# The first attention's weighted contexts, computed transposed at once

## The diff under test

The weighted contexts are computed transposed: the context rows (121x128) are stationary and the transposed probabilities (121x100) move, for each half of the channels, so that the product is already what the value product takes as stationary operand. The mixed rows, their transposes and one of the two copies are gone; the result alternates between PSUM banks 4 and 5. The value product of a batch, and with it VectorE's residual, comes one step of the pipeline earlier.

```diff
-        mix = carve(4 * W + 6 * CTX + 2 * NJ * T + 2 * D, 2, D, rows=T)
 # ScalarE
-            for i in range(NB + 4):
-                if 2 <= i < NB + 2:
+            for i in range(NB + 2):
+                if i >= 2:
                     b = i - 2
...
                     act.wait_ge(s("a_mix"), b + 1)
                     if b >= 2:
-                        act.wait_ge(s("a_mt"), b - 1)
-                    nc.scalar.activation(mix[:, b % 2, :], PB[4][0:T, 0:D], ACT.Copy).then_inc(s("a_mixsb"), 1)
-                if 3 <= i < NB + 3:
-                    b = i - 3
-                    act.wait_ge(s("a_mt"), b + 1)
-                    if b >= 2:
                         act.wait_ge(s("a_y"), b - 1)
-                    nc.scalar.activation(mixT[:, b % 2], bank3(5, KT, T), ACT.Copy).then_inc(s("a_mtsb"), 1)
+                    nc.scalar.activation(mixT[:, b % 2], bank3(4 + b % 2, KT, T), ACT.Copy).then_inc(s("a_mtsb"), 1)
 # VectorE
-            for i in range(NB + 4):
+            for i in range(NB + 3):
...
-                if i >= 4:
-                    b = i - 4
+                if i >= 3:
+                    b = i - 3
 # TensorE
-            for i in range(NB + 4):
+            for i in range(NB + 3):
...
                     pe.wait_ge(s("a_ptsb"), b + 1)
-                    if b >= 1:
-                        pe.wait_ge(s("a_mixsb"), b)
-                    for j in range(NJ):
-                        last = mm(PB[4][0:T, 0:D], pT[0:KEYS, b % 2, T * j:T * j + T], ctxN[0:KEYS, b, j, :],
-                                  j == 0, j == NJ - 1)
+                    if b >= 2:
+                        pe.wait_ge(s("a_mtsb"), b - 1)
+                    for d in range(KT):
+                        for j in range(NJ):
+                            last = mm(PB[4 + b % 2][:, T * d:T * d + T], ctxN[0:KEYS, b, j, 128 * d:128 * d + 128],
+                                      pT[0:KEYS, b % 2, T * j:T * j + T], j == 0, j == NJ - 1)
                     last.then_inc(s("a_mix"), 1)
-                if 3 <= i < NB + 3:
+                if i >= 3:
                     b = i - 3
-                    pe.wait_ge(s("a_mixsb"), b + 1)
-                    if b >= 1:
-                        pe.wait_ge(s("a_mtsb"), b)
-                    for d in range(KT):
-                        last = nc.tensor.transpose(PB[5][:, T * d:T * d + T], mix[:, b % 2, 128 * d:128 * d + 128],
-                                                   ident[0:T, 0:T])
-                    last.then_inc(s("a_mt"), 1)
-                if i >= 4:
-                    b = i - 4
                     pe.wait_ge(s("a_mtsb"), b + 1)
```

More of the change, by code:

```diff
@@ L409, in build @@
         names += ["a_fold", "a_foldsb", "a_t", "a_tsb", "a_c", "a_csb", "a_mask", "a_s", "a_max", "a_p", "a_cc", "a_ccsb", "a_pt",
-                  "a_ptsb", "a_mix", "a_mixsb", "a_mt", "a_mtsb", "a_y", "a_res"]
+                  "a_ptsb", "a_mix", "a_mtsb", "a_y", "a_res"]
         names += ["ld_ring0", "ld_ring1", "ld_ring2", "ld_down0", "ld_down1", "ld_down2", "b_zero", "lg", "b_mx", "b_sig", "b_oh", "b_pos", "b_slot",
```

## The computation

```python
def _L0_xattn_ref(query, key, value, mask, Wq, bq, Wk, bk, Wv, bv):
    Q = jnp.einsum('nkm,dm->nkd', query, Wq) + bq
    Kp = jnp.einsum('nkm,dm->nkd', key, Wk) + bk
    V = jnp.einsum('nkm,dm->nkd', value, Wv) + bv
    scores = jnp.einsum('nqd,nkd->nqk', Q, Kp) / jnp.sqrt(jnp.float32(DQ))   # DQ = 256
    scores = jnp.where(mask, jnp.float32(-1000000000.0), scores)
    w = jax.nn.softmax(scores, axis=2)
    y = jnp.einsum('nqk,nkd->nqd', w, V)
    return y

x = x + jnp.tanh(g_xattn[0]) * _L0_xattn_ref(_layernorm(x), ctx_1024, ctx_1024, mask, ...)
x = x + jnp.tanh(g_ffn[0]) * _L0_ffn_ref(_layernorm(x), ...)      # experts, top 1 of 16
```

## Baseline

| | before |
|---|---|
| median of 3 runs | 514.02 us (513.84 to 516.55) |
| the profiled execution's own time | 515.85 us |
| its span | 514.1 us |
| mean granted TensorE clock | 0.987 |
| TensorE matmul busy | 479.4 us, 93% |
| TensorE weight load busy | 322.0 us, 63% |
| VectorE busy | 262.8 us, 51% |
| ScalarE busy | 195.2 us, 38% |
| GpSimd busy | 149.6 us, 29% |
| share of TensorE in the chain that ended last | 75% |

### Its profile

How to read it: one execution, slowest core, us unless ns; L and a number is a source line. 1 busy time by engine, 2 the same in 40 slices (tenths; PEclk the granted TensorE clock), 3 DMA queues, 4 the chain that set the end, 5 groups by cost and what they waited for, 6 DMA issues and landing times.

```text
span 514.1 us, 9127 instructions
## 1 busy us (share of the span) xinstructions
PE 479.4 (93%) x3276; PEld 322.0 (63%) x3276; DVE 262.8 (51%) x653; ACT 195.2 (38%) x489; POOL 149.6 (29%) x182
## 2 busy tenths in 40 slices
PE   9989798999999889999999998889899899999991
PEld 8557564455456558888888876677667574444441
DVE  4467652122133767556759885886732226224351
ACT  1334331211113345545556666889841113100000
POOL 3231115010117205613326343330010776001142
PEclk9999999999999899999999999999998999999997
DMA  5999996589975776985534543568370253011100
GB/s 140 243 255 287 394 342 206 175 291 381 395 254 181 220 205 213 278 239 176 156 117 143 157 129 101 148 194 282 100 248 0 73 160 110 18 55 37 29 15 22
DMA packets 56873, 92.13 MB, mean 179 GB/s; under 512 B 10077, under 2 KB 44389, under 8 KB 56828
## 3 DMA queue, kind: packets, MB, share of 16 engines
q1 hardware_dynamic: 50076, 78.87, 49.8%
q0 software_dynamic: 5776, 12.13, 7.5%
q10 hardware_dynamic: 976, 0.53, 0.4%
HBM read 73.42 MB, written 18.43 MB: 179 GB/s over the span
## 4 chain that ended last, share of the span: by engine, by line
PE 75%; DVE 11%; issue 4%; ACT 3%; POOL 3%; DMA 2%; POOLq 0%; SPq 0%; ACTq 0%; DVEq 0%
PE pb L1653 69%; DVE nmx L1402 1%; DVE nmx L1458 1%; POOL xs_dram L710 1%; DMA hN<-yt_dram 1%; DVE prob L1465 1%; PE pb L1861 1%; DVE hN L1193 1%; PE pb L1663 1%; DVE x L1345 1%; PE pb L1970 1%; PE pb L1825 1%; PE pb L2103 1%; DMA xs_dram<-arena,slot 1%; DMA arena<-xs_dram 1%
## 5 line engine op out<-in xcount | busy, mean ns | idle before, releaser
L1653 PE MATMUL pb<-split 128*100 128x362 f32 (+3 forms) x352 | 83.4, 319 | 2.6 <-DVE nmx L1402 1.6
L1653 PE MATMUL pb<-ring,big 128*116 (+1 forms) x232 | 76.8, 578 | 0.0
L1402 DVE TENSOR_REDUCE nmx<-pb 100x1 f32<-100x361 f32 x128 | 62.4, 526 | 23.7 <-PE pb L1653 22.1
L1653 PEld LDWEIGHTS pb<-split 128*100 128x100 f32 (+2 forms) x352 | 58.7, 176 | 10.9 <-DVE nmx L1402 4.3
L1653 PEld LDWEIGHTS pb<-ring,big 128*116 128x116 f32 (+1 forms) x232 | 31.2, 162 | 42.0 <-issue 40.9
L1059 ACT ACTIVATE big<-pb 121x400 f32<-121x400 f32 (+1 forms) x96 | 48.2, 505 | 17.9 <-PE pb L1653 15.2
L778 POOL TENSOR_TENSOR shift<-consts,nmx 100x400 fp32r<-100x400 f32 x32 | 28.4, 887 | 71.1 <-DVE nmx L1402 68.0
L1653 PE MATMUL pb<-big,arena 121*32 121x100 f32 (+3 forms) x1072 | 40.9, 258 | 1.4 <-ACT arena L892 1.2
L1653 PE MATMUL pb<-hT,wgu 128*128 128x400 f32 (+1 forms) x112 | 33.9, 439 | 3.2 <-ACT tT L992 1.4
L1653 PEld LDWEIGHTS pb<-big,arena 121*32 121x32 f32 (+3 forms) x1072 | 29.2, 112 | 11.8 <-issue 3.2
L1653 PE MATMUL pb<-shift 100*121 100x400 f32 (+1 forms) x96 | 34.3, 358 | 0.1
(11 more groups left out here) (285 smaller groups left out, 831.9 us busy)
## 6 DMA issues: line engine op xcount, KB each, us to landing
ring<-in_L_ffn_gate_up_proj SPq DMA_DIRECT2D x12, 1024.0 KB, 10.1
split<-kx_dram SPq DMA_DIRECT2D x16, 724.0 KB, 5.5
ring<-in_L_ffn_down_proj SPq DMA_DIRECT2D x12, 512.0 KB, 7.8
kx_dram<-split POOLq DMA_DIRECT2D x16, 362.0 KB, 4.3
ctxbuf<-in_L_ffn_gate_up_proj SPq DMA_DIRECT2D x4, 1024.0 KB, 8.8
ring<-in_L_ffn_W_experts SPq DMA_DIRECT2D x4, 1024.0 KB, 10.2
ctxbuf<-in_ctxT SPq DMA_DIRECT2D x10, 361.0 KB
split<-qx_dram SPq DMA_DIRECT2D x32, 100.0 KB, 2.5
```

Of the source, the lines that this page charges most:

```text
L1402: nc.vector.tensor_reduce(nmx[:, t % 4, q:q + 1], PB[SB[n % 3]][0:T, 0:CTX], AX.X, ALU.max, negate=True) \
L1653: return nc.tensor.matmul(o, l, r, start=start, stop=stop)
```

## Measured

Run time went down by 0.65%.

Over 20 executions of each kernel, run beside each other, the changed kernel has a median of 512.0 us and the kernel before 515.3 us. The ratio is 0.9935 (95% interval 0.9915 to 0.9955): about 3.3 us faster, with 2.3 to 4.4 us in the interval. The prediction was 511.7 us, 2.3 us less than the 514.0 us known then. Executions more than 1.5% above the fastest of their kernel are left out of the ratios and of the median clocks.

What follows compares the result with a forecast made beforehand. The prediction took TensorE to set the pace in the first attention, with the gain in its drain. Its sum was 514.0 - 2.6 (drain) + 0.3 (scatter meeting weight loads) = 511.7 us, range 510.2 to 513.6 us.

Steps and rivals of the forecast that it cites:

- The drain's gain: End of the first attention: value product one step earlier, one step gone, normalised rows near 60.6, 2.6 us earlier.
- The counter-case: Attention steps: loads cannot run ahead, 0.19 us a record, step grows 0.8 us, about 518 us; slower-by-over-0.5% chance 0.07.
- The steady part: Attention steps before the last softmax: 0.12 us a step saved, mostly used up by the value product moved into the fourth step.
- passed on: Stage after the normalised rows: passes the drain's gain on, less 0.3 us where the scatter meets weight loads in flight.
- the forecast's bands: Whole kernel: faster by over 0.5% chance 0.41, within 0.5% 0.52, slower by over 0.5% 0.07.

## Afterwards

### Why the prediction was right

**The main cause of the measured outcome is the order.** The value product of a batch, and the residual behind it, come one step of the pipeline earlier, so the batches drain with one step less. With the old product kept, its copy and its transposes too, and only the order changed (the transposes of the mixed rows behind the scores), the kernel was 2.3 us faster than before (ratio 0.9955, 0.9924 to 0.9987); the whole change was 3.3 us faster (0.9935). From the last scores to the end of the six normalised rows that the next stage waits for, the kernel before took 14.58 us, the changed kernel 11.76 us in two profiles, and the old product in the new order 11.74 us. Of these 2.8 us, 2.3 us are statistics of the six batches on VectorE and GpSimd, which the rows had to wait for and which are now done before the last residual. The prediction said that a step "with its waits on copies and residual" goes and let the rows follow the residual at once; it did not name these statistics.

**The drain's gain was sized right.** The prediction laid the same pieces in the new order: from the start of batch 6's weighted contexts to the end of the rows 8.6 us instead of 11.25 us, 2.6 us less. Both profiles of the changed kernel have 8.70 us. Another 0.3 us, between the last scores and those weighted contexts, it did not count.

**The new form is worth little, as predicted.** The prediction let the weight load set the pitch: twelve records with 128 stationary columns at 0.11 us, 1.33 us instead of 1.28 us, less 0.17 us of transposes. The trace has 1.31 us, 0.109 us a record, though only 100 columns move. The prediction's 0.11 us came from sixteen records in 1.87 us, which is 0.117 us each; start to start they are 0.112 us apart (the first at 12.41 us, the next product at 14.21 us). The Trainium skill, page "TensorE: Matmul & The Clock Gate", section "LDWEIGHTS (loading the stationary operand)", gives the load as the number of stationary columns divided by 1.2 in ns, so an estimate of 107 ns for 128 columns. The distance from record to record in the trace agrees with it; the duration that the trace gives a load, 0.19 us, does not. The counter-case, that each record would cost its full load of 0.19 us, did not come, because the loads overlap. With the new form alone in the old order the stretch from the first weighted contexts to the end of the rows was 1.1 us shorter; on top of the new order it saves 0.14 to 0.46 us (30.25 us against 30.11 and 29.79 us in the two profiles). In the kernel's time the form's part is not clear of noise, as the intervals of 0.9955 and 0.9935 overlap.

**The steady part came out near nothing, as argued.** The prediction said that the earlier value product would mostly use up the savings of the steps before the last scores. That part is 0.2 us shorter than before in one profile of the changed kernel and 0.1 us longer in the other, whose clock was below full at its start. With the old product in the new order the extra value product of 0.86 us costs 0.3 us, because it falls for the most part into time in which TensorE waited at the start of the pipeline.

**More than passed on.** The prediction took off 0.3 us for transfers meeting each other behind the rows. That loss did not come: from the end of the rows to the expert stage's first gathered rows the kernel before takes 27.4 us and the changed one 27.3 and 27.5 us. Instead the expert stage became 0.7 us shorter, by a transfer of expert results that took 3.6 us instead of 4.3 us. In the four kernels with the new form it took 3.1 to 3.8 us, in the four with the old one 4.1 to 4.3 us; the cause is open, and the prediction had nothing of the kind.

**What is luck.** The 511.7 us came so near to the measured 512.0 us because the level was off as well: the kernel before was known as 514.0 us from three executions and had a median of 515.3 us beside the changed one. The gain was predicted as 2.3 us, at the edge of the measured 2.3 to 4.4 us. The terms above (the 0.3 us not lost, the 0.3 us not counted, the 0.7 us of the expert stage) add up to about 1.3 us in single profiles, where 1.0 us lies between the 2.3 us and the measured 3.3 us. And the likelier of the forecast's bands, within 0.5%, was not the one that came: 0.65% faster lies in the band that had a chance of 0.41.

**What the prediction did not see is the clock.** In five of the eight profiles the granted clock fell to 1.2 GHz for some microseconds, at once behind the drain (four) or at the next layer norm (one), and a fall behind the drain cost 1.7 or 3.3 us, as much as the whole gain. For the change it did not matter, since its median clock is that of before (0.990). For the new form in the old order it did: 1.1 us shorter in its stretch, and yet 2.4 us slower as a kernel, at a median clock of 0.984. Why that kernel's clock falls more often stays open.

### What to carry to other kernels

In a software pipeline over few batches, count what stands behind the last long stage: here one step less in the chain that drains was worth 2.8 us, and the trimming of each step 0.1 to 1.1 us in all. Ask also which side chain (here the statistics) is no longer waited for when a residual comes earlier. Price a product with few moving columns by its stationary columns as well: here 100 moving columns against 128 stationary ones cost 0.109 us a record, and a single moving column 0.112 us. And before a difference of half a per cent is put down to an edit, compare the mean granted clock of the executions as well as the time.

### What the runs showed of the hardware

- The mean granted clock of whole executions ran from 0.973 to 0.994. At 0.993 or 0.994 the kernel before had spans of 511.2 to 513.1 us, at 0.984 mostly of 515.7 to 517.6 us.
- A fall to 1.2 GHz behind the attention lasted about 7 us and stretched 5.85 us of TensorE's chain to 9.19 us; a shorter one, with the old product in the new order, stretched it to 7.54 us. The long one came after a drain in which TensorE was busy 1.49, 1.50, 1.08, 1.54 and 1.84 us of five windows of 2 us; the kernel before, with 1.49, 2.00, 1.18, 1.12 and 1.83 us, kept 2.4 GHz in its profile, and with extra products in its waits it fell. No run here tells what decides it.
- A float32 product is two records, each with its own weight load; a transpose is one. With 128 stationary columns the records follow each other at 0.109 us when 100 columns move and 0.112 us when one does, while the trace gives each load 0.19 us.
- The transfer of expert results that the next residual waits for took 3.1 to 3.8 us in the profiles of the four kernels with the new product and 4.1 to 4.3 us in the four with the old one, about 100 us behind the edit. No run tells why.
